# A decoder layer in one kernel: zero rows written in shares between the token loads, the last probabilities normalized on VectorE, and two more tiles summed in the shared loop

## What was changed

Four zero writes now follow each token load that the mixer's loop issues, instead of all 24 ahead of the loop. In attention steps 11 to 15 VectorE computes `pnorm` right behind the reciprocal, and GpSimd no longer does. The gathers of tiles 24 to 27 signal in two lots, tiles 26 and 27 are summed in the last pass of the shared loop, and the first 16 tiles get their scales ahead of the last `shared`; the final norm has four lots instead of five.

```diff
--- before.py
+++ after.py
@@ -196,6 +196,8 @@
             for i in (j, j + 2):
                 loads.append((t[name][j * 64:j * 64 + 64, i, :], w[lat].partition_broadcast(64)))
                 loads.append((t[name][64 - j * 64:128 - j * 64, i, :], w[mem].partition_broadcast(64)))
+    ZERO = XTG[0] // 8 // (MS // 2 - 1)
+    assert XTG[0] == XTG[1] == ZERO * 8 * (MS // 2 - 1)
     zr_rows = [r.rearrange("(z p r) d -> z p (r d)", p=P, r=8) for r in xs_rows]
     ve = a.sb("ve", [P, MTT])
     rstd = a.sb("rstd", [P, MTT])
@@ -236,13 +238,12 @@
         for dst, src in loads:
             sp.dma_start(dst, src).then_inc(s_gain, 16)
         sp.wait_ge(s_const, 6)
-        for g in range(2):
-            for z in range(XTG[g] // 8):
-                sp.dma_start(zr_rows[g][z], zero[:, :]).then_inc(s_zr, 16)
         with sp.Fori(1, MS // 2) as i:
             for j in range(2):
                 sp.wait_ge(s_xTp, i * 2 + (j - 1))
                 sp.dma_start(xin[j][:, :, :], x_steps[bass.ds(i * 2 + j, 1)].rearrange("a p t d -> p (a t) d")).then_inc(s_x[j], 16)
+                for z in range(ZERO):
+                    sp.dma_start(zr_rows[j][bass.ds((i - 1) * ZERO + z, 1)].rearrange("a p c -> p (a c)"), zero[:, :]).then_inc(s_zr, 16)
         sp.wait_ge(s_x[0], 16 * MS // 2)
         sp.wait_ge(s_x[1], 16 * MS // 2)
         sp.wait_ge(s_zr, 16 * XT // 8)
@@ -632,10 +633,10 @@
 
 
 SETS = [(4 * g, 4) for g in range(GT // 4)] + [(GT + 2 * p, 2) for p in range(6)] + [(28, 3), (31, 1)]
-LOTS = [(16, 2), (18, 2), (20, 2), (22, 2), (24, 4), (28, 3), (31, 1)]
-
-
-ENDS = [(0, 16), (16, 10), (26, 2), (28, 3), (31, 1)]
+LOTS = [(16, 2), (18, 2), (20, 2), (22, 2), (24, 2), (26, 2), (28, 3), (31, 1)]
+
+
+ENDS = [(0, 16), (16, 12), (28, 3), (31, 1)]
 
 
 def lot_of(i):
@@ -663,6 +664,7 @@
     NSH = TILES // G4
     LATE = range(SH0, 6)
     LAST = AS * UNITS
+    BUSY = 11
     ctx_rows = ctx_in.rearrange("(k i j) q d -> j k q i d", k=AS, j=2)
     xs_g = [r.rearrange("(g i p) d -> g p i d", i=G4, p=P) for r in xs_rows]
     y_g = [r.rearrange("(g i p) d -> g p i d", i=G4, p=P) for r in y_rows]
@@ -1447,7 +1449,7 @@
             for s in range(first, UNITS):
                 around(k, par, s)
                 n, p2, u, there = unit(k, par, s + 2)
-                if there:
+                if there and not (isinstance(k, int) and k >= BUSY):
                     pl.wait_ge(s_rc, n + 1)
                     at_least(pl, s_T, n - 1)
                     pl.tensor_tensor(pn[u % 2][:, :, :], pr[u % 2][:, :, :],
@@ -1712,6 +1714,11 @@
                     dve.wait_ge(s_P, n * 4 + 4)
                     at_least(dve, s_pn, n - 1)
                     dve.reciprocal(rec[u % 2][:, :], sm[u % 2][:, :]).then_inc(s_rc, 1)
+                if there and isinstance(k, int) and k >= BUSY:
+                    dve.wait_ge(s_rc, n + 1)
+                    at_least(dve, s_T, n - 1)
+                    dve.tensor_tensor(pn[u % 2][:, :, :], pr[u % 2][:, :, :],
+                                      rec[u % 2][:, :].rearrange("p (c o) -> p c o", o=1).broadcast_to([P, 4, P]), ALU.mult).then_inc(s_pn, 1)
                 if s == 5 and routed(k):
                     route_hot(k)
                 if s == 7 and tail:
@@ -1884,7 +1891,7 @@
                 sums(10 + 2 * q, 2)
             if q == 7:
                 sums(24, 2)
-        shared(NSH - 1)
+                sums(26, 2)
 
         def scales(number, lo, n):
             dve.wait_ge(s_csd, number + 1)
@@ -1892,13 +1899,16 @@
             dve.wait_ge(s_crs, number + 1)
             dve.scalar_tensor_tensor(out=c_nb[:, lo:lo + n], in0=c_mv[:, lo:lo + n, 0], scalar=-1.0, in1=c_rs[:, lo:lo + n],
                                      op0=ALU.mult, op1=ALU.mult).then_inc(s_cnb, 1)
-        for number, (lo, n) in enumerate(ENDS):
-            if lo > GT:
-                sums(lo, n)
-            if number:
-                scales(number - 1, *ENDS[number - 1])
-                moments(lo, n)
-        scales(len(ENDS) - 1, *ENDS[-1])
+        scales(0, *ENDS[0])
+        shared(NSH - 1)
+        moments(*ENDS[1])
+        sums(*ENDS[2])
+        scales(1, *ENDS[1])
+        moments(*ENDS[2])
+        sums(*ENDS[3])
+        scales(2, *ENDS[2])
+        moments(*ENDS[3])
+        scales(3, *ENDS[3])
     return (sync, tensor, scalar, gpsimd, vector), lead
```

## What the kernel has to compute

```python
x = _layernorm(x + attn(x, W_in, conv_w, conv_b, W_dt, A_proj, B_proj, C_proj, W_out))   # selective scan
x = _layernorm(x + xattn(ctx_1024, x, ln_m_g, ln_m_b, ln_l_g, ln_l_b, Wq, Wkv, Wout))
x = _layernorm(x + ffn(x, router_w, router_bias, gate_w, up_w, down_w, sgate_w, sup_w, sdown_w))
...
# xattn: 16 heads of 64
dots = jnp.einsum('bhid,bhjd->bhij', q, k) * scale
attn = jax.nn.softmax(dots, axis=-1)
out = jnp.einsum('bhij,bhjd->bhid', attn, v)
...
# ffn
scores = jax.nn.softmax(flat @ router_w.T + router_bias)
topk_scores, topk_idx = jax.lax.top_k(scores, 4)
h = silu(einsum('nd,ehd->neh', flat, gate_w)) * einsum('nd,ehd->neh', flat, up_w)
out = (sel * topk_scores[:, :, None]).sum(axis=1)          # sel: the chosen experts' outputs
out = out + silu(flat @ sgate_w.T) * (flat @ sup_w.T) @ sdown_w.T
```

## The kernel as it stood

| what | before |
|---|---|
| median of 3 runs (lowest to highest) | 1017.86 us (1016.45 to 1017.92) |
| profiled execution, its own time | 1016.51 us |
| its span | 1014.7 us |
| TensorE busy over the span | 894.3 us (88%) |
| VectorE busy | 706.5 us (70%) |
| ScalarE busy | 631.5 us (62%) |
| GpSimd busy | 493.1 us (49%) |
| 24 to 60 us: TensorE busy, granted clock, share of the DMA engines | 12.34 us of 36, 0.68, 0.82 |
| 657 to 690 us (an attention step with scatters): TensorE, VectorE, GpSimd busy | 31.09, 23.12, 23.54 us of 33 |
| 368 to 402 us (attention without scatters): TensorE, VectorE, GpSimd busy | 32.59, 24.85, 14.87 us of 34 |
| zero writes: number, size, median time to landing | 24, 512 KB, 5.4 us |

### One profiled run, no edit

How to read it: one execution, slowest core, us unless ns; L and a number is a source line. 1 busy time by engine, 2 the same in 40 slices (tenths; PEclk the granted TensorE clock), 3 DMA queues, 4 the chain that set the end, 5 groups by cost and what they waited for, 6 DMA issues and landing times.

```text
span 1014.7 us, 19668 instructions
## 1 busy us (share of the span) xinstructions
PE 894.3 (88%) x5990; PEld 751.6 (74%) x5992; DVE 706.5 (70%) x1726; ACT 631.5 (62%) x1827; POOL 493.1 (49%) x573
## 2 busy tenths in 40 slices
PE   6439899899999999999999899999879979998991
PEld 4326566578888888878887778778669979996771
DVE  3418899776676777667777877677777645795656
ACT  6428888668777776777767667666435534553325
POOL 1000100445434434344343777776557767777774
PEclk9769999999999999999999999999989988999996
DMA  8760010000000000000000032000347766872224
GB/s 278 300 246 12 10 32 0 12 11 12 12 5 9 10 10 10 0 10 11 12 11 2 22 100 89 22 25 24 110 125 213 220 178 180 220 203 73 53 52 114
DMA packets 86918, 77.07 MB, mean 76 GB/s; under 512 B 8768, under 2 KB 76736, under 8 KB 85952
## 3 DMA queue, kind: packets, MB, share of 16 engines
q1 hardware_dynamic: 78656, 59.43, 19.4%
q0 software_dynamic: 8192, 16.79, 6.0%
HBM read 38.44 MB, written 35.65 MB: 73 GB/s over the span
## 4 chain that ended last, share of the span: by engine, by line
PE 46%; issue 20%; POOL 13%; DVE 11%; ACT 9%; DMA 1%; DVEq 0%; ACTq 0%; POOLq 0%
POOL xs_rows L624 7%; PE PZ L1087 6%; PE PB L933 6%; PE PA L1079 6%; PE PU L1051 5%; PE PB L1113 4%; POOL pnorm L1453 3%; PE PA L1192 3%; PE PZ L1192 3%; PE PB L1172 3%; PE PU L1202 2%; PE PZ L1164 2%; ACT probs L1291 2%; PE PA L1164 2%; DVE nmx L1671 1%
## 5 line engine op out<-in xcount | busy, mean ns | idle before, releaser
L1291 ACT ACTIVATE probs<-PA,nmx 128x128 f32<-128x128 f32 x512 | 181.6, 368 | 149.6 <-DVE nmx L1671 149.1
L1453 POOL TENSOR_TENSOR pnorm<-probs,rec 128x512 f32<-128x512 f32 x128 | 134.2, 1048 | 221.5 <-DVE rec L1714 221.1
L630 POOL DMA_INDIRECT got<-y_rows,rows x128 | 125.4, 979 | 45.5 <-issue 37.5
L624 POOL DMA_INDIRECT xs_rows<-xall,rows x128 | 126.6, 989 | 42.2 <-issue 33.5
L1087 PE MATMUL PZ<-pT,kvtok 128*128 128x512 f32 x256 | 133.0, 601 | 13.1 <-DVE pT L1699 13.0
L933 PE MATMUL PB<-lat_hi,m_parts 128*128 128x256 f32 x492 | 139.5, 346 | 4.7 <-DVE lat_lo L1659 4.2
L1079 PE MATMUL PA<-kvT,qT 128*128 128x128 f32 x1024 | 135.0, 275 | 0.1
L1699 DVE COPY pT<-PB 128x512 f32<-128x512 f32 x128 | 88.2, 689 | 58.5 <-PE PB L1113 57.7
L1079 PEld LDWEIGHTS PA<-kvT,qT 128*128 128x128 f32 x1024 | 125.3, 191 | 0.6 <-issue 0.2
L1051 PE MATMUL PU<-oT_hi,n_parts 128*128 128x256 f32 x512 | 122.4, 302 | 1.1 <-DVE oT_lo L1677 1.0
L1671 DVE TENSOR_REDUCE nmx<-PA 128x4 f32<-128x512 f32 x128 | 87.5, 684 | 42.7 <-PE PA L1079 42.3
(11 more groups left out here) (254 smaller groups left out, 2067.3 us busy)
## 6 DMA issues: line engine op xcount, KB each, us to landing
xs_rows<-zero_rows SPq DMA_DIRECT2D x24, 512.0 KB, 5.4
xj<-xs_rows SPq DMA_DIRECT2D x48, 256.0 KB
y_rows<-yj SPq DMA_DIRECT2D x48, 256.0 KB, 2.8
xin<-in_x_dram SPq DMA_DIRECT2D x8, 256.0 KB, 3.5
raw<-in_ctx_dram SPq DMA_DIRECT2D x32, 64.0 KB, 2.3
raw<-xall SPq DMA_DIRECT2D x32, 64.0 KB, 2.1
xs_rows<-xall,rows POOLq DMA_INDIRECT x128
w<-in_L_ffn_gate_w_dram SPq DMA_DIRECT2D x2, 1024.0 KB, 6.5
```

Of the source, the lines that this page charges most:

```text
L624: pl.indirect_dma_start(xs_rows[g][:, :], bass.IndirectOffsetOnAxis(ap=rows[:, k, i:i + 1], axis=0), xall[:, i, :], None).then_inc(s_sc[g] ...
L630: pl.indirect_dma_start(got[:, i % GT * TOPK + k, :], None, y_rows[:, :], bass.IndirectOffsetOnAxis(ap=rows[:, k, i:i + 1], axis=0)).then_ ...
L1291: act.activation(pr[u % 2][:, c, :], psS[u % 2][:, c * P:c * P + P], ACT.Exp, bias=nmx[u % 2][:, c:c + 1], accum_out=sm[u % 2][:, c:c + 1] ...
L1453: pl.tensor_tensor(pn[u % 2][:, :, :], pr[u % 2][:, :, :], rec[u % 2][:, :].rearrange("p (c o) -> p c o", o=1).broadcast_to([P, 4, P]), AL ...
```

## Forecast, written ahead of the run

The prediction took the kernel to be bound, where the change first acts, by a token load queued behind 24 zero writes. Gains of 30.7 us (mixer), 1.5 (attention) and 0.7 (tail), 33 in sum, gave 985 us, range 981 to 990.

## On the chip

New time over old: 0.968, so faster.

The changed kernel takes 984.77 us, median of 4 runs (984.44 to 984.96), against 1017.89 us of the kernel before (median of 4): a ratio of 0.968 (95% interval 0.9668 to 0.9692), 33.1 us less by the medians. The profiled execution took 984.86 us, with a span of 983.0 us against 1014.7.

What follows compares the result with a forecast made beforehand.

Steps and rivals of the forecast that it cites:

- main term: Mixer step 2: token load issued ahead of most zero writes; 29.2 us of stall and about 1.5 of low-clock work go, together 30.7.
- way to the other side: Mixer and attention: delayed token loads give back 29 us, VectorE's extra 23 lie on the path; about 1025 us; slower: 0.01.
- mixer's term: Mixer from step 2: all later stages hang on the stalled load, so 29.2 us plus about 1.5 go, together 30.7.
- attention's term: Last five attention steps: 38 products move from GpSimd to VectorE; 1.5 us gained, from 3 lost to 4 gained.
- the balance: Last five attention steps: of some 7 us TensorE waits for GpSimd, part goes, part returns as later row maximum; 1.5 gained.
- worry in the forecast: Last five attention steps: VectorE gets some 4.7 us more per step; at worst its extra 23 us lie wholly on the path.
- tail's term: Tail: last gather issues at 1001.94 wherever the sums stand; two tiles summed earlier and one lot fewer save some 0.7 us.

## Looking back

### Why the prediction came so close, and which of its terms were off

The forecast was 985 us (981 to 990), as a sum of 30.7 us from the mixer, 1.5 from the last attention steps and 0.7 from the tail. The kernel went from 1017.89 to 984.77 us. The main term was right in its mechanism and 3.1 us too large. That the total fits to 0.2 us is luck: the mixer was 3.1 us too high and the tail 1.9 us, the attention 4.3 us too low, and these errors cancelled but for 0.7 us. The way to the other side that the forecast gave, 1025 us, does not follow from its terms: 985 us with 29 us given back and 23 us of VectorE on the path is 1037 us.

**The main cause: the order of one DMA queue.** The forecast said that TensorE's idle time of 29.19 us in the mixer was a token load that the sync queue issued only behind 24 zero writes, and that four writes behind each load instead would take it away. That is what happened. Written in shares and with nothing else changed, the kernel took 990.44 us, 27.6 us less by the ratio (25.5 to 29.6). With the 24 writes in one piece and only the load of the stalled step ahead of them it took 997.35 us: that stall went while the writes ran at full rate, and the next load, behind them, kept TensorE waiting for 6.69 us. With all writes put behind the mixer's loads, the rest as in the changed kernel, it took 985.07 us, where the changed kernel with its shares takes 984.77. So what cost the time was the place of the load in the issue order, not the 12.6 MB; and the loads behind the first have room for four writes ahead of them: the load issued at 36.31 us, right behind four, is wanted by the transposes at 60.22 us. The Trainium skill, page "DMA: Bandwidth & Descriptors", section "Queues, rings and completion order", says that each DMA engine takes the descriptors of one ring in ring order. The trace agrees as far as it shows it: the load issued at 60.95 us, right behind the writes, was used at 66.7, 5.7 us later, where loads landed in 2.8 us at the least. The larger part, 28.63 us, passed before the issue, since the queue issued one write in 1.19 us.

**The mixer's term was about 3 us too large.** The forecast added 1.5 us for work that had run at the low clock after the stall. That gain did come: at the first products behind the stall the lead was 31.24 us, 1.9 us more than at the transposes. But it was given back. The forecast took the rest of the mixer to follow TensorE, and that step failed. TensorE before and after, start, us, line (`n_parts` is an operand that VectorE prepares):

```profile
74.37 0.51 PE L339 MATMUL PU<-xT_hi,winT_hi 128*128 128x512 f32 x1
...
76.26 1.75 PE L142 MATMUL PB<-xwout_raw,wkvT 64*128 64x128 f32 x16 [0.22 <-DVE n_parts L159]
77.95 0.50 PE L369 MATMUL PA<-delta_hi,aT_hi 128*128 128x512 f32 x1
```

```profile
43.13 0.51 PE L340 MATMUL PU<-xT_hi,winT_hi 128*128 128x512 f32 x1
...
46.46 2.24 PE L142 MATMUL PB<-xwout_raw,wkvT 64*128 64x128 f32 x16 [1.65 <-DVE n_parts L159]
48.63 0.79 PE L370 MATMUL PA<-delta_hi,aT_hi 128*128 128x512 f32 x1
```

VectorE, whose chain had stood too, moved only 29.8 us earlier (its first `n_parts` from 75.53 to 45.73), so TensorE now waits 1.65 us for it instead of 0.22; behind that wait 16 small products took 2.24 us instead of 1.75 and a product of 512 columns 0.79 instead of 0.50, and the lead was 28.2 us at the next step. One mixer step later the clock was lower again. Both kernels wait 3.0 us there for VectorE's sum `h`; the products behind that wait, before and after:

```profile
116.55 0.51 PE L339 MATMUL PU<-xT_hi,winT_hi 128*128 128x512 f32 x1 [3.02 <-DVE h L316]
116.89 0.40 PE L339 MATMUL PU<-xT_lo,winT_hi 128*128 128x512 f32 x1
```

```profile
88.38 0.69 PE L340 MATMUL PU<-xT_hi,winT_hi 128*128 128x512 f32 x1 [3.01 <-DVE h L317]
88.86 0.63 PE L340 MATMUL PU<-xT_lo,winT_hi 128*128 128x512 f32 x1
```

The granted clock of that mixer step was 1.00 before (115.8 to 134.4 us) and 0.91 in the changed kernel (87.7 to 107.75), which took 1.5 us longer for it. It was 0.92 with the shares alone and also with all writes behind the mixer's loads, so it takes no writes beside the step to lower it. It was 1.00 where the writes stay in one piece behind one load. And with the queue of the kernel before it was 1.00 with the new tail alone, but 0.86 with VectorE's product alone, whose step took 21.2 us instead of 18.55 and whose last sum of the mixer started at 228.08 us, against 224.34 and 224.53. What decides when the clock goes down was not found. The trace of the kernel before also comes from an execution 1.4 us faster than the median (1016.51 against 1017.89), so the 26.7 us between the two traces and the 27.6 us of the runs do not contradict each other.

**The attention's term was about 4 us too small.** The forecast gave 1.5 us for moving 38 products from GpSimd to VectorE, with up to 4. Alone, this part took the kernel to 1012.39 us, 5.8 us less by the ratio (3.9 to 7.7). The product costs 0.69 us on VectorE, 0.07 more than forecast. The step that failed is the balance: the forecast saw some 7 us in which TensorE waited for GpSimd's product and counted 1.5 of them as gained; the rest would stay or come back as a later row maximum on VectorE. In steps 12 to 15 TensorE's weight loads waited 6.2 us for the product before and 1.8 us after, and ScalarE's wait for the row maximum did not grow but fell, from 39.8 to 34.8 us. Part of what VectorE and ScalarE got back shows around two row scalings (`x2s`) that end a layer norm. This is the timeline before at 667.92 us, GpSimd, VectorE and ScalarE, some lines of it (`kvtok` is another product of GpSimd, `f_rstd` the inverse root that the scalings need):

```profile
665.84 1.01 POOL L624 DMA_INDIRECT xs_rows<-xall,rows  x1 [0.17 <-issue]
...
667.16 0.72 POOL L1468 TENSOR_TENSOR f_rstd<-f_ve,mhalf 128x2 f32<-128x2 f32 x1
...
667.88 1.26 POOL L1482 TENSOR_TENSOR kvtok<-kvn,shift 128x512 f32<-128x512 f32 x1
...
667.92 2.30 DVE L1651 TENSOR_SCALAR x2s<-a_h,f_mv,f_rstd 128x128 f32<-128x128 f32 x2 [0.61 <-POOL f_rstd L1468]
...
669.10 1.03 POOL L1453 TENSOR_TENSOR pnorm<-probs,rec 128x512 f32<-128x512 f32 x1
...
670.14 0.68 DVE L1671 TENSOR_REDUCE nmx<-PA 128x4 f32<-128x512 f32 x1
...
670.85 0.37 ACT L1291 ACTIVATE probs<-PA,nmx 128x128 f32<-128x128 f32 x1 [3.38 <-DVE nmx L1671]
```

and the same place after, at 639.58 us:

```profile
637.16 1.28 POOL L1484 TENSOR_TENSOR kvtok<-kvn,shift 128x512 f32<-128x512 f32 x1
...
638.98 0.69 DVE L1720 TENSOR_TENSOR pnorm<-probs,rec 128x512 f32<-128x512 f32 x1
...
639.58 0.63 DVE L1653 TENSOR_SCALAR x2s<-a_h,f_mv,f_rstd 128x128 f32<-128x128 f32 x2
...
640.14 0.68 DVE L1673 TENSOR_REDUCE nmx<-PA 128x4 f32<-128x512 f32 x1
```

Before, the scatter and the small row statistics stood in one queue with the product; VectorE waited 0.61 us for the root, then needed 2.30 us for two small operations while GpSimd ran `kvtok` and `pnorm`, and the row maximum and ScalarE's exponentials came late (3.38 us). After, the two operations take 0.63 us. The Trainium skill, page "SBUF — State Buffer", section "Who interferes with whom", says that a VectorE instruction in a two-port mode, which `tensor_scalar` can enter, and GpSimd contend for one shared pair of SBUF ports, and that whichever issues first holds the pair for its whole instruction while the other is blocked. The trace agrees in the lengths: 2.30 us is the 1.26 of `kvtok` and the 1.03 of `pnorm`, and where `pnorm` alone ran beside the pair (at 700.90 us) it took 1.33. No row shows the mode. But the shorter pair is not the gain by itself: with VectorE doing the product also in steps 8 to 10, in which GpSimd sends no scatters, the pair fell from 1.53 to 0.60 us there, and the kernel took 1017.19 us against 1017.20. One such step grew from 31.69 to 33.44 us, the next from 32.28 to 32.91, and the third, with VectorE's ranking in it, from 36.87 to 40.73. In the step of 31.69 us TensorE had not waited once for GpSimd's product, so there was nothing to win there; VectorE was busy for 5.5 us more, and 1.75 of them came out as time. So the worry in the forecast, VectorE's longer queue, was real, and was outweighed only where GpSimd's queue also held the scatters, and not in each such step: the first of the five took 0.2 us longer, and the last gained 2.6. How the 5.8 us divide between TensorE's wait for the product, the wait for the root and the scalings is not shown.

**The tail's term had the wrong sign.** The forecast gave 0.7 us for two tiles summed earlier and one lot fewer, and said that GpSimd issues its last gather at the same point wherever the sums stand. That step failed. The tail changed alone made the kernel 1.0012 times as long (1.0000 to 1.0024). Two things are in its trace and in that of the whole change. First, the sums of four tiles now form one unbroken run of 16 on VectorE (4.29 us), and the gather that GpSimd issues in it takes 2.85 us instead of 0.95, which puts off every later gather. Elsewhere in the loop a run of 16 sums stood before as well, and it stretches a gather too (2.31 us); VectorE and GpSimd before:

```profile
924.63 1.14 DVE L1753 SCALAR_TENSOR_TENSOR sh<-got,wts,xall 128x128 f32<-128x128 f32 x4
925.69 3.23 DVE L1753 SCALAR_TENSOR_TENSOR sh<-got,wts,sh 128x128 f32<-128x128 f32 x12
...
927.42 2.31 POOL L630 DMA_INDIRECT got<-y_rows,rows  x1 [0.30 <-issue]
```

The gathers follow one another with no gap but the issue up to the end, so a stretched one lies on the path: all 128 took 163.1 us before and 164.4 after. Second, the scales of 12 tiles now stand behind the sums of the lot of three, which wait for a gather, and ScalarE stands for 5.15 us; its last row starts 9.34 us after the last gather's issue, and 8.65 before. The other traces bear out the sign, which the runs leave at the edge of their interval: from the first gather to the end of the span it took 175.3 to 176.1 us in the five kernels with the old tail, and 176.7, 177.0 and 177.7 us in the three with the new one.

The three parts alone give 27.6 + 5.8 - 1.2 = 32.2 us, the whole 32.6 by its ratio (31.4 to 33.8): they add up.

### What to carry to other kernels

When an engine stands idle for a small load, look at what the issuing queue had to issue ahead of it: the 27.6 us here came from order alone, at an unchanged number of bytes, and a bulk write with a late deadline goes in portions behind the loads with an early one. Credit a removed stall with its own length and no more until the other engines' chains have been moved by the same amount, for the next wait is set by whichever moved least. Move work off a queue where that queue holds back several engines, and only in those steps: the same move in three more steps, in one of which VectorE already had its ranking, lost all that it had won in five.

### What the runs showed of the hardware that was not expected

- The sync queue took 28.63 us to issue 24 writes of 512 KB, 1.19 us for each, and 3.04 us for four: a long list of large writes holds up the issue of what follows, not only its transfer.
- A gather issued by GpSimd takes 0.95 us, but 2.85 us when VectorE runs 16 multiply-adds of 128x128 without a gap beside it (4.29 us), and 2.31 us under another run of 16 (2.59 in the changed kernel); beside runs of 8 it took 1.03 and 1.04 us.
- Two row scalings of 128x128 on VectorE took 2.30 us when two products of GpSimd (1.26 and 1.03 us) ran beside them from their start, 1.33 us beside the second alone, 1.53 to 1.55 where the first was already under way, and 0.60 to 0.63 us without either.
- After an idle time of 3.0 us in the mixer TensorE's granted clock was sometimes lower in the next step (0.91, in one kernel 0.86) and sometimes not (1.00), with the same instructions; the mixers of identical code ended up to 3.7 us apart, 2.7 us of it in that step.
